# An attention and expert kernel on one core: TensorE's loop over an expert's tiles placed at the head of a block of instruction memory

### Which function is being tuned?

```python
xn = _layernorm(x)
probs = jax.nn.softmax(xn @ router_w.T, axis=-1)
w = _top_p_weights(probs, 0.9)
out = 0
for e in range(8):
    g = jax.nn.silu(xn @ gate_w[e].T)      # 256 -> 512
    u = xn @ up_w[e].T                     # 256 -> 512
    y = g * u @ down_w[e].T                # 512 -> 256
    out = out + y * w[:, e:e + 1]
result = x + attention(xn) + out
```

### What was edited?

As the pair of straight tile and loop stands four times in the program, this is done four times. What each engine computes, and every wait and signal, stay as they were.

```diff
@@ -1572,7 +1572,7 @@
                     pe.wait_ge(wsplit, (e + 1) * PIECES)
                     pe.sem_inc(pe_gate, 1)
                     tile(e, par, True)
-                with pe.Fori(1, n):
+                with nc.Fori(1, n, engines=[mybir.EngineType.PE], head_slot={mybir.EngineType.PE: 0}):
                     tile(e, par)
                 tiles.step()
```

### Where does the old version spend its time?

The page is one execution under the profiler, slowest core; times in us unless marked ns, Lnnn a source line. Parts: engine busy times, 40 slices in busy tenths (PEclk is TensorE's granted clock), DMA queues, the critical chain, the costliest instruction groups (busy, mean ns, idle before and its releaser), DMA issues.

```text
span 722.8 us, 19069 instructions
## 1 busy us (share of the span) xinstructions
PE 697.9 (97%) x6664; PEld 652.7 (90%) x6665; DVE 495.6 (69%) x1133; ACT 420.5 (58%) x997; POOL 355.3 (49%) x301
## 2 busy tenths in 40 slices
PE   8999999999999988999999999999999999999992
PEld 7778888888888867999999999999999999999992
DVE  6889898898988876557557557556656656557551
ACT  4666767666676636557546556545556546556551
POOL 4044241434425333666655555565556655566652
PEclk9999999999999999999999999999999999999997
DMA  4412131212305122535445446435535535533342
GB/s 157 138 31 87 34 117 38 79 58 59 112 5 167 25 75 73 134 59 125 83 62 134 76 62 143 68 59 102 102 59 106 107 59 105 104 62 59 59 60 28
DMA packets 51290, 59.13 MB, mean 82 GB/s; under 512 B 9280, under 2 KB 47680, under 8 KB 51264
## 3 DMA queue, kind: packets, MB, share of 16 engines
q0 software_dynamic: 19200, 26.64, 22.9%
q1 hardware_dynamic: 32064, 32.16, 14.9%
HBM read 37.15 MB, written 21.63 MB: 81 GB/s over the span
## 4 chain that ended last, share of the span: by engine, by line
PE 91%; DVE 4%; ACT 1%; issue 1%; DMA 0%; POOL 0%; DVEq 0%; ACTq 0%; POOLq 0%
PE A L1213 12%; PE A L1215 11%; PE A L1214 11%; PE ring L1213 10%; PE ring L1214 10%; PE ring L1215 10%; PE ring L1300 4%; PE ring L1273 3%; PE S L1213 3%; PE S L1215 3%; PE S L1214 3%; PE A L1496 3%; PE ring L1283 1%; PE S L1273 1%; PE A L1367 1%
## 5 line engine op out<-in xcount | busy, mean ns | idle before, releaser
L477 POOL DMA_INDIRECT out<-ybuf,s_idx x98 | 158.8, 1621 | 77.9 <-DVE ybuf L1125 57.8
L467 POOL DMA_INDIRECT xg<-gather_table,g_idx x98 | 98.3, 1003 | 107.5 <-ACT g_idx L723 92.2
L1151 DVE TENSOR_TENSOR h_lo<-h,h_hi 128x256 fp32r<-128x256 f32 x196 | 83.4, 426 | 81.3 <-ACT h_hi L755 81.2
L755 ACT ACTIVATE h_hi<-h 128x256 fp32r<-128x256 f32 x196 | 81.9, 418 | 65.0 <-DVE h L1147 62.2
L1213 PE MATMUL ring<-w_hi,h_hi 128*128 128x256 f32 x392 | 113.9, 291 | 1.2 <-DVE h_lo L1151 1.1
L1213 PE MATMUL A<-gT_hi,w_hi 128*128 128x256 f32 x392 | 109.5, 279 | 0.3 <-DVE gT_lo L1113 0.3
L1214 PE MATMUL ring<-w_lo,h_hi 128*128 128x256 f32 x392 | 109.4, 279 | 0.0
L1215 PE MATMUL ring<-w_hi,h_lo 128*128 128x256 f32 x392 | 109.3, 279 | 0.0
L1214 PE MATMUL A<-gT_lo,w_hi 128*128 128x256 f32 x392 | 109.2, 279 | 0.0
L1215 PE MATMUL A<-gT_hi,w_lo 128*128 128x256 f32 x392 | 109.2, 278 | 0.0
L1213 PEld LDWEIGHTS ring<-w_hi,h_hi 128*128 128x128 f32 x392 | 73.7, 188 | 2.1 <-DVE h_lo L1151 1.9
(11 more groups left out here) (258 smaller groups left out, 1958.8 us busy)
## 6 DMA issues: line engine op xcount, KB each, us to landing
w_raw<-wffn SPq DMA_DIRECT2D x72, 192.0 KB
xa<-x SPq DMA_DIRECT2D x8, 512.0 KB, 4.5
gather_table<-xna SPq DMA_DIRECT2D x8, 512.0 KB, 3.1
xr<-x SPq DMA_DIRECT2D x8, 512.0 KB, 4.3
out<-yout SPq DMA_DIRECT2D x8, 512.0 KB, 3.3
out<-ybuf,s_idx POOLq DMA_INDIRECT x100, 3.9
xg<-gather_table,g_idx POOLq DMA_INDIRECT x98
w_raw<-wqk_nat SPq DMA_DIRECT2D x1, 512.0 KB, 4.8
```

The lines of the kernel that those rows point to most:

```text
L467: pool.indirect_dma_start(out=xg[:, sub, :], out_offset=None, in_=table, in_offset=bass.IndirectOffsetOnAxis(ap=g_idx[:, sub:sub + 1], axi ...
L477: pool.indirect_dma_start(out=out, out_offset=bass.IndirectOffsetOnAxis(ap=s_idx[:, sub:sub + 1], axis=0), in_=ybuf[:, sub, :], in_offset= ...
L755: a.activation(h_hi[:, ic, :], h[:, ic, :], ACT.Copy).then_inc(hhi_ok, 1)
L1151: v.tensor_tensor(h_lo[:, ic, :], h[:, ic, :], h_hi[:, ic, :].bitcast(F32), ALU.subtract).then_inc(hlo_ok, 1)
```

### How fast was the old version?

| | |
|---|---|
| median of 3 runs | 725.4 us (725.02 to 726.19) |
| the profiled execution | 724.55 us, its span 722.8 us |
| PE busy | 697.9 us, 97% of the span, 6664 matmuls |
| PEld, DVE, ACT, POOL busy | 652.7, 495.6, 420.5, 355.3 us |
| share of PE in the chain that ended last | 91% |
| mean granted TensorE clock | 0.991 |

### Did it help?

Run time went up by 0.61%.

The changed kernel takes 729.58 us (median of 5 runs, 728.09 to 730.1) against 725.31 us before on the same chip: 4.3 us slower, ratio 1.0061 with a 95% interval of 1.0050 to 1.0072. The profiled execution took 728.85 us, its span 727.1 us.

A forecast was written before the change was run, and what follows sets the result against it. The prediction took TensorE to bound the expert stage. From 725.31 us before, a gain of 3 us from the faster pitch less some 0.5 us for jumps gave 723.0 us, range 717 to 730.

The forecast's parts named there:

- TensorE bounds the expert stage: Expert stage: TensorE busy throughout, so its time is the number of tiles times one period, mean 8.80 us.
- The period of a tile: Expert loops: placement can change the pitch, 8.63 or 8.92 us; bodies at a block's head run faster more often, gaining 3 us.
- No fetch in each iteration: Expert loops: instruction fetch is small, 26 packets in the whole span, so no refetch per iteration to save.
- The jumps to fresh blocks: Loop entries: at most one added taken branch each, 8 in all, costing some 0.5 us together.
- The strongest way to the other side: Expert loops: placement locks the slow pitch in every loop and padding costs entries something, 731 us; slower by over 0.2%: 0.30.

The follow-up runs named there:

- slot 215: Expert 0's loop at slot 215, otherwise as the changed kernel with the other three expert loops at slot 0: 725.13 us against 724.51, ratio 1.0009.
- slot 187: Expert 0's loop at slot 187, otherwise as the changed kernel with the other three expert loops at slot 0: 727.87 us against 724.51, ratio 1.0045.

### Why was the prediction wrong?

The main cause of the 4.3 us is one late fetch of instructions, at the entry of expert 0's loop, together with the fall of TensorE's clock in the idle time that it made. Placed at slot 0, the loop's head came to lie in a block whose fetch began only 0.76 us after the branch to it, at 284.88 us. The branch took 3.64 us and TensorE stood idle for 3.3 us. With this one loop at slot 0 and the other three as before the kernel took 729.11 us against 724.94; with the other three at slot 0 and this one as before, 725.08; with this one at slot 32 of the block ahead, 724.53; and with all of this code moved, so that the fetch began 5.4 us before the branch, 725.54.

- **TensorE bounds the expert stage, one tile after another without waits.** Right. That is also why a stall at the stage's start came through to the end: from expert 1's first tile to the last, both kernels take 369.96 us.
- **The period of a tile, 8.63 or 8.92 us, hangs on where the loop body lies, and bodies at a block's head spend more time at the faster one, worth 3 us.** This is the step that failed, and it set the direction. From expert 1 on, the periods come in the same order in both kernels to 0.02 us, and in the same order with the code moved and with expert 0's loop at slot 32. In expert 0's loop the order does differ between kernels, but not by place: with slot 0 for all loops but this one, its code lies where it lay before, and the periods are 8.93, 8.92, 8.63 us where the kernel before has 8.92, 8.63, 8.62. With slot 0 for this loop alone, five of its periods come to 44.60 us, against 43.93 with slot 0 for all four, again with the same code up to there; in that kernel expert 1's tiles came in another order too. No placement without a stall was faster beyond its interval than the kernel before, so the 3 us of gain did not appear anywhere. The two paces were really in the profile; that they belonged to code placement was only argued. The kernel before already spoke against it: its 8.63 us (406.73 to 415.36) and its 8.92 us (520.82 to 529.74) belong to one loop, that of the even experts, in the first and the second pass of the outer loop, and an address does not change between two passes.
- **No fetch in each iteration.** Right: 14 blocks of 16,384 bytes were fetched before and 17 after for 49 tiles, and after 449 us there were none, though the outer loop went round twice more. The Trainium skill, "Advanced Engine Details and Errata", section ISA Cache, gives TensorE 128 KB in blocks of 256 instructions. The packets of 16,384 bytes agree with the block's size, and the outer loop that isn't fetched again agrees with a store of several blocks.
- **The jumps to fresh blocks cost 0.5 us in all.** This term was mis-sized, and its form was wrong. Seven jumps cost nothing measurable, as their branches took 0.17 to 0.29 us while TensorE had queued work; one cost 4.3 us. The price isn't per jump. It depends on how long before the jump the fetch of the target's block began, and so on how far behind a block's start the jump stands: with expert 0's loop moved so that expert 1's branch stood by count 2 instructions behind a block's start, that branch took 3.44 us, with 30 instructions 0.50 us.
- **The strongest way to the other side: a slow pace locked in every loop, 731 us.** The side was right and the time near, but not the mechanism. The pace did not change.

The 4.3 us by the two traces, from the last matmul of the opening tile on, which starts 0.15 us earlier in the changed kernel (284.40 for 284.55): the first matmul of the loop starts 3.62 us after the last of the opening tile instead of 0.59, so +3.03. The granted clock falls to 0.50 within that gap, and the 48 matmuls of gate and up take 8.15 us (288.02 to 296.17) instead of 5.76 (285.14 to 290.90), so +2.39. From there to the fourth matmul of the next gate and up (299.79 and 295.58) it is 3.62 us instead of 4.68, so -1.06. In the kernel before, TensorE waits there twice for VectorE's h_lo, idle for 0.17 and 0.28 us, and by the starts, which are spaced wider around each wait, the two cost nearly 1 us; in the changed kernel VectorE has caught up during the stall. The sum is +4.36 us, and the medians differ by 4.27. So the clock added some four fifths of the 3.03 us once more.

Not settled: why the clock fell here and not at expert 1's entry when the stall was moved there. The idle time there was shorter (2.5 us for 3.3) and what ran ahead of it was denser (PE busy 4.00 of 4.00 us for 3.28 of 4.00); the runs don't part the two. Nor is it shown what exactly starts a fetch. By count, and at some 1.7 us for 30 instructions, an estimate from one weight load and one matmul every 0.12 us, the packet started 0.4 us ahead of the entry into the block before it in one kernel (slot 215) and 1.0 us behind it in another (slot 187). And it is not shown why expert tiles run at two paces, with others between (8.72 to 8.83 us). The runs show only that kernels with the same code at the same place differ in it.

### What carries over to other kernels?

To place a loop at a block's head is free only if the block ahead of it is entered early enough for the next one to arrive: here the fetch had to start some 3 us before the jump; look where the loop head would lie by itself, and if that is just behind a boundary, choose a slot in the same block (slot 32 cost nothing) instead of slot 0. The slot also moves all code behind it, so look at the entries that follow: slot 187 freed expert 0's entry and put a stall of 2.5 us into expert 1's, 727.87 us. An idle time put down to "issue", with no semaphore behind it, at the first pass of a piece of code can be a late fetch; a long branch with an instruction packet starting inside it settles that. Add to its length what the clock loses behind it. And where the same instructions run at two paces in one profile, their address is no candidate for the cause.

### What did the runs show of the hardware?

- A jump into a block not yet present held the sequencer for 3.44 to 3.76 us; a jump into one that was present took 0.17 to 0.39 us, and one whose block was on its way for 2.1 us took 0.50 us. The Trainium skill, "Advanced Engine Details and Errata", section Control Flow Timing, has about 51 ns for a plain branch and about 108 ns for one with a compare. The loop-closing branches here took 207 to 252 ns when taken and 76 or 83 ns when not, and the jumps over padding 169 ns at the least. The measurement decides.
- A block is fetched before anything jumps to it: with expert 1's branch 30 instructions behind a block's start, the next block's packet started 2.1 us before the branch, and with expert 0's loop at slot 32 a packet started at 284.87 us with no jump out of the block. When it starts isn't fixed by the code's place alone: in two kernels with the same code up to expert 0's loop, that of the kernel before and that with slot 0 for the other three loops, the packet came at 285.12 us and at 288.01 us.
- In one idle time of 3.34 us the granted clock fell to 0.50, 1.9 us after the last matmul had ended, and it stayed there for some 5 us of work behind the gap; an idle time of 2.48 us behind denser work brought no fall.
